# Opening orders of a float32 megakernel set anew on all five engines: first weight piece and mask ahead of row tiles 1 to 3

## The diff under test

Only the head of the five lists is set anew; the steps are the same ones, and from LX6 (SyncE), P8 (TensorE), X6 (ScalarE), R3 (VectorE) and XR6 (GpSimd) on all but a few stand as before. In the lists below "..." is the part that stands unchanged.

- SyncE: LW0.0 leads; LM0 is third; LW0.1 comes ahead of LX2; LX4 goes behind the masks; LW2.0, LW3.0 and LX5 go ahead of the store RS2, with RS0 ahead of it too.
- VectorE: CB0 and CM0 come right behind CA0.1, then W0.0 (which was GpSimd's), and only then the statistics SN1 and SN2. R0 moves far forward.
- GpSimd: takes W0.1, W0.2, W0.3, LN2.0, LN2.1, LN3.1, LN4.0 and W2.0, which were VectorE's.
- ScalarE: CA0.0 ahead of TC0.0; HB0.0.0 and HB0.0.1 early.
- TensorE: P1 ahead of TX2.1, P2 and P3 follow TX3.0, CP2, CP3 and TX4 among P4 to P8.

```diff
 (SyncE)
-    LX0 LX2 LM0 LX1 LX3 LW0.0 LW0.1 LM1 LX4 LW1.1 LW1.0 LM2 LM3 LI LW2.0 LK LY LX5 RS2 LW3.0 ST2 RS0 LX6 LX8 RS1 RS4
+    LW0.0 LX0 LM0 LX1 LW0.1 LX2 LM1 LX3 LW1.0 LW1.1 LM2 LM3 LK LY LX4 LW2.0 LI LW3.0 LX5 RS0 RS2 LX6 ST2 LX8 RS1
 ...
 (TensorE)
-    TX0.0 TX0.1 CP0 P0 TX1.0 TX1.1 CP1 TX2.0 TX2.1 P1 P2 CP2 TX3.0 P3 TX3.1 K P4 CP3 TX4.0 P5 TX4.1 P6 P7 P8 P9 P10
+    TX0.0 TX0.1 CP0 P0 TX1.0 TX1.1 TX2.0 CP1 P1 TX2.1 TX3.0 P2 P3 K P4 CP2 P5 CP3 TX3.1 P6 TX4.0 P7 TX4.1 P8 P9
 ...
 (ScalarE)
-    TC0.0 CA0.0 TC0.1 H4 H6 HB0.0.2 CA1.1 CA1.0 TC1.0 H2 H0 TC1.1 HB0.0.0 HB0.0.3 HB0.1.0 CA2.1 CA2.0 TC2.0 TC2.1
-    HB0.1.1 HB0.0.1 H1 TC3.0 H3 CA3.0 TC3.1 H5 HB0.7.0 H8 HB0.2.0 H7 X6 TC4.0 H10 TC4.1 H9 H11 BA6 TC5.0 X8 HB0.4.0
+    CA0.0 TC0.0 TC0.1 HB0.0.0 HB0.0.1 CA1.1 CA1.0 TC1.0 H0 TC1.1 TC2.0 H7 H6 HB0.0.3 H2 H1 H4 HB0.0.2 CA2.1
+    HB0.1.0 H5 TC3.0 CA2.0 TC2.1 CA3.0 HB0.1.1 H3 HB0.7.0 TC3.1 HB0.2.0 H8 X6 TC4.0 H10 TC4.1 H9 H11 BA6 TC5.0
 ...
 (VectorE)
-    SN0 SN2 LN0.0 CA0.1 SN1 CB0 CM0 SN3 W0.1 W0.2 W0.3 LN1.1 LN2.0 LN2.1 V4 CB1 CM1 SN4 V2 V0 R1 W1.1 LN3.0 LN3.1
-    CB2 VB0.0.2 LN4.1 VB0.0.0 VB0.0.3 CA3.1 LN4.0 CM2 V1 VB0.0.1 W2.0 QC3 V3 CB3 KD VB0.1.1 QC2 VB0.1.0 CM3 SN5 R2
-    R0 VB0.7.0 V5 V6 VB0.2.0 QC6 QC7 R3 T0.0.3 V8 LN5.0 V10 V7 T0.0.1 V9 T0.0.2 T0.0.4 QC12 VB0.4.0 QC14 V11 R4
+    SN0 LN0.0 CA0.1 CB0 CM0 W0.0 SN1 SN2 LN1.1 CB1 SN3 V0 CM1 R0 LN3.0 W1.1 VB0.0.0 V1 VB0.0.3 V2 R1 VB0.0.1 V6
+    CA3.1 SN4 CB2 CB3 VB0.0.2 KD VB0.1.1 R2 CM2 V4 VB0.1.0 V5 LN4.1 QC3 CM3 QC2 V3 SN5 VB0.7.0 VB0.2.0 QC6 QC7
+    R3 T0.0.3 V8 LN5.0 V10 V7 T0.0.1 V9 T0.0.2 T0.0.4 QC12 VB0.4.0 QC14 V11 R4 VB0.6.0 N6 QC13 R5 N7 R6 S3.2 N8
 ...
 (GpSimd)
-    SR0 LN0.1 SR2 SR1 W0.0 LN1.0 W1.0 SR4 SR3 W3.0 XR6 SR5 LN5.1 XR8 XR7 XR9 S3.1 XR11 XR10 S3.4 XR12 DT0.2 XR13
+    SR0 LN0.1 W0.1 W0.2 SR1 W0.3 LN1.0 SR2 LN2.0 LN2.1 SR3 W1.0 SR4 LN3.1 LN4.0 W2.0 W3.0 XR6 SR5 LN5.1 XR8 XR7
 ...
```

More of the change, by code:

```diff
@@ L125 @@
-    ST111 ST112 ST113 TS0 TS1
-    """,
-    """
-    TX0.0 TX0.1 CP0 P0 TX1.0 TX1.1 CP1 TX2.0 TX2.1 P1 P2 CP2 TX3.0 P3 TX3.1 K P4 CP3 TX4.0 P5 TX4.1 P6 P7 P8 P9 P10
-    P11 TX5.0 TX5.1 P12 BP6 P13 P14 P15 P16 BP7 BP8 P17 P18 BP9 P19 P20 P21 P22 P23 BP10 BP11 P24 P25 P26 P27 BP12
-    BP13 P28 P29 P30 P31 BP14 P32 P33 P34 P35 P36 P37 BP15 G0 P38 P39 P40 P41 P42 P43 P44 P45 P46 P47 P48 P49 P50
-    P51 P52 P53 P54 P55 P56 G1 P57 P58 E0.0.1 E0.1.1 E0.0.2 E0.1.2 E0.0.6 E0.1.6 E0.0.5 E0.1.5 E0.0.7 E0.1.7 E0.0.4
@@ L132 @@
[L132 to L136, removed]
@@ L137 @@
-    """,
-    """
-    TC0.0 CA0.0 TC0.1 H4 H6 HB0.0.2 CA1.1 CA1.0 TC1.0 H2 H0 TC1.1 HB0.0.0 HB0.0.3 HB0.1.0 CA2.1 CA2.0 TC2.0 TC2.1
-    HB0.1.1 HB0.0.1 H1 TC3.0 H3 CA3.0 TC3.1 H5 HB0.7.0 H8 HB0.2.0 H7 X6 TC4.0 H10 TC4.1 H9 H11 BA6 TC5.0 X8 HB0.4.0
-    X7 HB0.6.0 BC6 TC5.1 BA7 BA8 X9 BC7 BA9 H13 X10 BC9 BC8 H12 X11 H14 PB3.0 BA11 H15 PB4.0 HB0.3.0 BA10 H16 X12
-    X13 QS24 HB0.5.0 H20 H19 H17 BC10 H18 BC11 BA12 H22 BA13 QS26 X15 QS28 X14 H23 H25 BC12 H21 D0 H24 BA14 PB4.1
-    H27 QO30 H26 QS29 QS33 H28 H32 PB5.0 BA15 BC13 QS35 D1 BC14 H34 H31 QO37 QS36 H30 PB5.1 H33 H29 QS40 H36 PB6.0
@@ L144 @@
[L144 to L158, removed]
@@ L159 @@
-    """,
-    """
-    SN0 SN2 LN0.0 CA0.1 SN1 CB0 CM0 SN3 W0.1 W0.2 W0.3 LN1.1 LN2.0 LN2.1 V4 CB1 CM1 SN4 V2 V0 R1 W1.1 LN3.0 LN3.1
-    CB2 VB0.0.2 LN4.1 VB0.0.0 VB0.0.3 CA3.1 LN4.0 CM2 V1 VB0.0.1 W2.0 QC3 V3 CB3 KD VB0.1.1 QC2 VB0.1.0 CM3 SN5 R2
-    R0 VB0.7.0 V5 V6 VB0.2.0 QC6 QC7 R3 T0.0.3 V8 LN5.0 V10 V7 T0.0.1 V9 T0.0.2 T0.0.4 QC12 VB0.4.0 QC14 V11 R4
-    VB0.6.0 N6 QC13 R5 N7 R6 S3.2 N8 S3.3 QC15 R7 QC18 QC19 V12 N9 VB0.3.0 V13 V14 QC22 V15 QC23 BD V16 DT0.1 R8
-    PB3.1 GA0 DT0.4 S4.1 VB0.5.0 V17 V19 V18 S4.3 V20 S4.2 DT0.3 N10 S4.4 QC28 N11 VD0 V21 QC31 V23 V22 V26 N12 V25
@@ L166 @@
[L166 to L175, removed]
@@ L176 @@
-    VB1.6.2 VB1.6.3 QC64 S9.1 QC60 S9.4 QM60 V58 QC65 V56 V59 QM64 V57 S10.1 V60 QR64 QR60 QM66 V62 S10.2 QR66 V61
-    S10.3 S10.4 QM65 QC67 QR65 QM67 QR67 V63 QC70 V64 S11.1 V67 V68 S11.2 QC73 V65 QM70 QM72 QR70 V70 QM73 S11.4
-    QR72 QC74 QM74 V66 V69 QR73 QC77 QR74 QM77 QR77 V71 V75 V74 S12.3 S12.1 QM79 S12.2 QR79 QC80 V76 S12.4 V72 QM80
-    V73 QR80 UT1.1.0 UT1.1.1 VU1.1.0 VU1.1.1 UT1.3.0 QC83 UT1.3.1 QM83 UT1.2.1 QC84 QR83 UT1.2.0 VU1.5.1 QM84
-    UT1.4.0 UT1.4.1 QR84 QM85 VU1.2.0 QC86 VU1.2.1 VU1.6.1 QR85 VU1.6.0 QM86 VU1.5.0 VU1.7.1 VU1.4.0 QR86 EG1.0.0
@@ L181 @@
-    VU1.7.0 EG1.1.0 EA1.0.0 EG1.0.1 VU1.4.1 VB2.0.0 VU1.3.0 EG1.1.1 EG1.0.3 VU1.3.1 EA1.0.3 EA1.1.0 EA1.0.2 EA1.1.3
-    VB2.2.0 VB2.1.0 EA1.0.1 VB2.2.1 EA1.1.2 EA1.1.1 T2.1.1 T2.0.3 EG1.2.0 VB2.1.1 T2.1.3 VB2.0.1 EG1.3.0 EA1.2.0
-    EA1.3.0 T2.0.2 T2.1.4 T2.0.4 EG1.2.1 VB2.4.1 VB2.3.0 VB2.0.3 EG1.3.1 VB2.4.0 VB2.3.1 EG1.2.3 VB2.0.2 EA1.2.3
-    EG1.3.3 EA1.2.2 EA1.3.3 V78 VB2.2.2 EA1.2.1 VB2.1.2 EA1.3.1 EA1.3.2 T2.2.1 VB2.2.3 T2.3.1 VB2.1.3 V77 T2.3.3
-    T2.2.2 VB2.3.2 VB2.3.3 T2.3.2 T2.2.4 T2.3.4 VB2.4.2 VB2.4.3 V79 V80 VB2.5.0 VB2.5.1 VB2.5.2 VB2.5.3 V81 VB2.6.3
@@ L186 @@
-    VB2.6.0 QC88 V82 S13.1 V83 VB2.6.1 VB2.6.2 S13.2 V85 QC92 V84 QM88 QR88 S14.1 S13.3 S13.4 V86 S14.2 V92 V89 QC93
-    QM92 V90 V87 QM93 V88 QR92 QR93 S14.3 QM94 V93 QC95 S14.4 V91 QC98 QR94 S15.3 QM95 S15.2 QR95 QM100 QR100 QC101
-    V97 QM101 V94 QR101 V99 QC102 QM98 V96 V98 QR98 V95 QM102 S15.4 QC105 QM105 V100 QR105 QC108 QM107 V102 V101
-    QM108 QR108 QR107 QC111 QC112 QM111 QR111 QM112 QR112 QM113 TQ0 QR113 TM0 TQ1 TR0 TM1 TR1
-    """,
-    """
-    SR0 LN0.1 SR2 SR1 W0.0 LN1.0 W1.0 SR4 SR3 W3.0 XR6 SR5 LN5.1 XR8 XR7 XR9 S3.1 XR11 XR10 S3.4 XR12 DT0.2 XR13
@@ L193 @@
-    XR14 S5.4 XR15 S7.2 EG0.1.3 T1.0.1 T1.0.4 EG0.3.3 T1.2.1 S9.2 S11.3 EG1.1.3 T2.0.1 T2.1.2 T2.2.3 S15.1 QR102
+    LW0.0 LX0 LM0 LX1 LW0.1 LX2 LM1 LX3 LW1.0 LW1.1 LM2 LM3 LK LY LX4 LW2.0 LI LW3.0 LX5 RS0 RS2 LX6 ST2 LX8 RS1
+    RS4 LX7 LT6 ST6 ST3 RS3 ST12 LX9 LT7 LT8 LX10 ST7 LX11 ST13 RS5 ST14 RS6 LT9 ST15 LX13 LX12 RS8 DL0 LX14
+    ST19 ST23 RS7 LX15 LT10 ST18 LT11 ST22 LT12 RS9 DS0.0 DS0.1 DL1 RS11 RS10 ST28 ST25 ST31 ST30 LT13 DS1.0
+    DS1.1 ST32 LT14 DL2 ST37 ST35 LT15 RS12 ST39 DS2.0 DS2.1 RS13 DL3 ST44 ST38 ST42 DS3.0 DS3.1 LG8.1 ST49 ST45
@@ new lines @@
+    LG8.0 LU0.1.1 LU0.7.0 ST46 LU0.7.1 LU0.1.0 LE0.0.0 LU0.3.0 ST51 LU0.3.1 ST52 LD0.0.0 LD0.0.3 LU0.2.0 LD0.1.0
+    LU0.2.1 LD0.1.1 LD0.0.1 LD0.1.2 LE0.0.1 LE0.1.1 LE0.1.0 LD0.0.2 RS14 LE0.0.3 LD0.3.0 LE0.1.3 ST58 LD0.1.3
+    LD0.2.0 ST56 LE0.0.2 LE0.1.2 LE0.2.0 LD0.2.1 LE0.3.0 LD0.3.1 LD0.3.2 ST55 LD0.2.3 ST57 LG9.0 LE0.2.1 LD0.2.2
+    LB0 LB2 LE0.3.3 LE0.3.1 LE0.2.3 LE0.2.2 RS15 LB3 LD0.3.3 LG10.0 LE0.3.2 LG9.1 LR0 LR1 LR2 LG10.1 LB1 LR3
+    LG11.0 LB4 ST60 LR5 ST64 LR4 LG11.1 ST66 LB6 ST67 ST65 LB7 LR6 LB8 LB5 LB10 LB9 ST70 LR8 LR9 LR7 ST72 LG12.0
@@ new lines @@
+    LB12 LR10 LG12.1 ST73 LU1.1.0 LR11 LB11 LU1.1.1 ST77 LU1.7.0 ST74 LU1.7.1 LR13 LB14 LD1.0.0 LU1.3.0 LB13
+    LU1.3.1 ST80 ST79 LR12 LR14 LU1.2.0 LB15 LU1.2.1 LD1.0.1 LD1.1.0 LE1.0.0 LD1.1.2 LD1.1.1 LR15 LE1.1.0
+    LD1.1.3 LD1.0.3 LD1.0.2 LE1.0.1 LD1.3.0 LE1.1.1 LE1.0.3 LD1.2.0 LE1.1.3 LE1.0.2 ST83 ST84 LG13.0 LE1.1.2
+    LD1.2.2 LE1.3.0 LE1.2.0 LD1.3.1 LD1.2.1 LE1.3.1 LE1.2.1 LD1.3.3 LB19 LD1.3.2 LE1.2.3 LE1.3.3 LB16 ST85
+    LE1.2.2 LD1.2.3 LB17 LE1.3.2 LR16 LG13.1 ST86 LG14.0 LR19 LB18 LR18 LG14.1 LG15.0 LR20 ST88 LR17 ST92 LB20
@@ new lines @@
+    ST93 LG15.1 LB22 ST94 LB21 LR22 LR23 LR21 LB23 ST95 ST100 LR24 ST101 LB27 LB25 LB24 ST98 ST102 LB26 LR28
+    LR25 LR27 LB28 LR29 LR26 LB30 ST105 LR31 LB29 LR30 ST107 ST108 LB31 ST111 ST112 ST113 TS0 TS1
+    """,
+    """
+    TX0.0 TX0.1 CP0 P0 TX1.0 TX1.1 TX2.0 CP1 P1 TX2.1 TX3.0 P2 P3 K P4 CP2 P5 CP3 TX3.1 P6 TX4.0 P7 TX4.1 P8 P9
+    P10 P11 TX5.0 TX5.1 P12 BP6 P13 P14 P15 P16 BP7 BP8 P17 P18 BP9 P19 P20 P21 P22 P23 BP10 BP11 P24 P25 P26
+    P27 BP12 BP13 P28 P29 P30 P31 BP14 P32 P33 P34 P35 P36 P37 BP15 G0 P38 P39 P40 P41 P42 P43 P44 P45 P46 P47
@@ new lines @@
+    P48 P49 P50 P51 P52 P53 P54 P55 P56 G1 P57 P58 E0.0.1 E0.1.1 E0.0.2 E0.1.2 E0.0.6 E0.1.6 E0.0.5 E0.1.5
+    E0.0.7 E0.1.7 E0.0.4 E0.1.4 E0.0.3 E0.1.3 E0.2.1 E0.3.1 E0.2.2 E0.3.2 E0.2.6 E0.3.6 E0.2.5 E0.3.5 E0.2.7
+    E0.3.7 E0.2.4 E0.3.4 E0.2.3 E0.3.3 P59 P60 P61 P62 P63 P64 P65 P66 P67 P68 P69 P70 P71 P72 P73 P74 P75 P76
+    P77 P78 P79 P80 P81 P82 P83 P84 P85 P86 E1.0.1 E1.1.1 E1.0.2 E1.1.2 E1.0.6 E1.1.6 E1.0.5 E1.1.5 E1.0.7
+    E1.1.7 E1.0.4 E1.1.4 E1.0.3 E1.1.3 E1.2.1 E1.3.1 E1.2.2 E1.3.2 E1.2.6 E1.3.6 E1.2.5 E1.3.5 E1.2.7 E1.3.7
@@ new lines @@
+    E1.2.4 E1.3.4 E1.2.3 E1.3.3 P87 P88 P89 P90 P91 P92 P93 P94 P95 P96 P97 P98 P99 P100 P101 P102 P103 P104
+    P105 P106 P107 P108 P109 P110 P111 P112 P113 P114
+    """,
+    """
+    CA0.0 TC0.0 TC0.1 HB0.0.0 HB0.0.1 CA1.1 CA1.0 TC1.0 H0 TC1.1 TC2.0 H7 H6 HB0.0.3 H2 H1 H4 HB0.0.2 CA2.1
+    HB0.1.0 H5 TC3.0 CA2.0 TC2.1 CA3.0 HB0.1.1 H3 HB0.7.0 TC3.1 HB0.2.0 H8 X6 TC4.0 H10 TC4.1 H9 H11 BA6 TC5.0
+    X8 HB0.4.0 X7 HB0.6.0 BC6 TC5.1 BA7 BA8 X9 BC7 BA9 H13 X10 BC9 BC8 H12 X11 H14 PB3.0 BA11 H15 PB4.0 HB0.3.0
@@ new lines @@
```

(33 more changed lines are left out.)

19 lines of the change are left out of this document (added).

## What the kernel has to compute

```python
x = L0_attn_data                                   # (2, 1024, 1024) float32
xn = layernorm(x)
bm = mask.reshape(32, 32, 32, 32).sum(axis=(1, 3)) > 0     # one flag for each 32x32 block
w = (weight blocks) * bm
s = xn @ w.T + bias                                # masked linear layer
base = xn @ W_org.T
coeffs = softmax((xn.mean(axis=1) @ Wq.T) @ lora_keys.T / sqrt(128))
h = einsum('bsi,eir->bser', xn, lora_down)
delta = einsum('be,bser,ero->bso', coeffs, h, lora_up)
g = silu(base + delta)
out = x + s * g
```

## Baseline

| | us or share |
|---|---|
| time, three runs | 430.23, 430.11, 429.53 |
| span of the profiled execution | 427.9 |
| PE busy | 414.2 (97%) |
| DVE busy | 382.6 (89%) |
| ACT busy | 240.8 (56%) |
| POOL busy | 52.7 (12%) |

### Its profile

How to read it: one execution, slowest core, us unless ns; L and a number is a source line. 1 busy time by engine, 2 the same in 40 slices (tenths; PEclk the granted TensorE clock), 3 DMA queues, 4 the chain that set the end, 5 groups by cost and what they waited for, 6 DMA issues and landing times.

```text
span 427.9 us, 6112 instructions
## 1 busy us (share of the span) xinstructions
PE 414.2 (97%) x1857; PEld 336.1 (79%) x1857; DVE 382.6 (89%) x592; ACT 240.8 (56%) x427; POOL 52.7 (12%) x61
## 2 busy tenths in 40 slices
PE   6699999999999999999999999999999999999995
...
DVE  5789989999899999799999989889899999997556
...
PEclk9699999999999999999999999999999999999999
...
GB/s 299 408 409 185 125 146 303 312 225 288 221 306 313 300 289 163 364 379 303 295 382 268 61 123 196 170 369 360 295 368 371 352 100 124 94 227 236 189 249 162
DMA packets 45280, 110.51 MB, mean 258 GB/s; under 512 B 4928, under 2 KB 6208, under 8 KB 44480
## 3 DMA queue, kind: packets, MB, share of 16 engines
...
## 4 chain that ended last, share of the span: by engine, by line
PE 36%; DMA 6%; DVE 6%; issue 4%; ACT 2%; SPq 1%; DVEq 0%; ACTq 0%
PE psA L1011 12%; PE psA L1012 12%; PE psA L1013 12%; DMA b_hi<-d_dram 2%; DMA d_snaps<-d_dram 1%; DMA b_raw<-in_up_dram 1%; DMA s_in<-s_dram 1%; DMA xres<-in_x_nat_dram 1%; DVE cst L1509 1%; DVE a_lo L1394 1%; DVE b_lo L1394 1%; DVE b_raw L1404 1%; SPq L974 0%; DVE cst L1477 0%; ACT cst L1295 0%
## 5 line engine op out<-in xcount | busy, mean ns | idle before, releaser
L1011 PE MATMUL psA<-b_hi,a_hi 128*128 128x512 f32 (+1 forms) x444 | 173.4, 391 | 0.6 <-ACT snaps L1279 0.6
L1013 PE MATMUL psA<-b_hi,a_lo 128*128 128x512 f32 (+1 forms) x444 | 172.1, 388 | 0.0
L1012 PE MATMUL psA<-b_lo,a_hi 128*128 128x512 f32 (+1 forms) x444 | 172.0, 387 | 0.0
L1011 PEld LDWEIGHTS psA<-b_hi,a_hi 128*128 128x128 f32 x444 | 83.4, 188 | 18.4 <-ACT snaps L1279 1.3
L1013 PEld LDWEIGHTS psA<-b_hi,a_lo 128*128 128x128 f32 x444 | 83.4, 188 | 17.3
L1012 PEld LDWEIGHTS psA<-b_lo,a_hi 128*128 128x128 f32 x444 | 83.4, 188 | 16.4
L1394 DVE TENSOR_TENSOR b_lo<-b_raw,b_hi 128x512 fp32r<-128x512 f32 (+2 forms) x78 | 59.6, 790 | 0.2 <-ACT b_hi L1235 0.2
L1235 ACT ACTIVATE b_hi<-b_raw 128x512 fp32r<-128x512 f32 (+2 forms) x66 | 44.7, 716 | 20.4 <-DVE b_raw L1401 5.1
L1279 ACT ACTIVATE snaps<-psA 128x512 f32<-128x512 f32 x39 | 23.1, 591 | 39.6 <-PE psA L1013 39.6
L1221 ACT ACTIVATE a_hi<-s_raw 128x512 fp32r<-128x512 f32 x52 | 31.7, 623 | 15.3 <-DVE s_raw L1385 13.6
L1394 DVE TENSOR_TENSOR a_lo<-s_raw,a_hi 128x512 fp32r<-128x512 f32 x52 | 35.1, 689 | 1.0 <-ACT a_hi L1221 0.8
...
## 6 DMA issues: line engine op xcount, KB each, us to landing
...
```

What stands on the lines that cost most here:

```text
L1011: nc.tensor.matmul(ps, l_hi, r_hi, start=first, stop=False, skip_group_check=True)
L1012: nc.tensor.matmul(ps, l_hi, r_lo, start=False, stop=False, skip_group_check=True)
L1013: return nc.tensor.matmul(ps, l_lo, r_hi, start=False, stop=over, skip_group_check=True)
```

## Timing with the edit

Run time stayed within half a per cent, up by 0.45%.

The changed kernel takes 431.82 us (median of 15 runs, 429.51 to 434.4) beside 430.11 us (15 runs): ratio 1.0045, interval 1.0027 to 1.0064, so slower by about 1.9 us by the ratio and 1.7 us by the two medians. The forecast was 426.2 us.

A forecast was written before the change was run, and what follows sets the result against it. TensorE, busy 97% of the span, was taken to bound the kernel. P0's start 2.3 us earlier plus about 2 us from the clock made 4.3, expected net 3.9: 426.2 us, range 423.0 to 428.7.

The forecast's parts named there:

- Mask 0 arrives as before: Before P0: two megabytes are queued up to and with mask 0 in both orders, so it still lands at 9.32 us.
- P0 starts 2.3 us earlier: Opening: spread about 1.8 us earlier, first weight piece 0.69 us on VectorE for 1.05, so P0 starts near 12.1.
- About 2 us back from the clock during P0: P0: low clock cost about 3.1 us; a shorter pause returns about 2, as GpSimd's three 1.05 us pieces pace P0.
- Moving work to GpSimd offsets VectorE's extra steps: Ahead of P2 and P4: VectorE's row, weight and lo steps take back a few tenths; work moved to GpSimd offsets this.
- A gain is kept to the end: After the opening: net gain of 3.9 us stays to the end, because TensorE waits for almost nothing later.
- The way named for a slower result: P0 and P1: GpSimd's chain delays them, half clock costs 3.3 us, lo splits add a wait; about 431.5 us; slower 0.07.
- a wait added by reshuffled lo splits: Last item of the way to a slower result: reshuffled lo splits add a wait; no place or size given.

## Looking back

### Why the prediction was wrong

**The main cause.** The changed kernel is slower because the change gave GpSimd the 128x2048 mask multiply of weight quadrant B12. It ran from 37.40 to 41.42 us, and a lo split of quadrant B21 (VectorE's subtraction of the rounded part from the raw weights, both inputs in SBUF), begun at 37.83, was held for 3.45 us (4.67 instead of 1.22). TensorE waited 2.15 us for it ahead of P6, the seventh of its products P0, P1, ..., then ran most of P6 at the lower clock level, 1.58 us longer (4.42 for 2.84). That is 3.7 us, against a lead of 2.0 us at the start of P4, of which 0.7 us was transposes and a mask spread put behind P4; so P8 started 2.5 us later than before. With this multiply back on VectorE and the rest of the change kept, the split took 1.22 us, P6 did not wait and the kernel took 430.48 us, ratio 1.0003 (0.9979 to 1.0027) to the kernel before, where the whole change gave 1.0045 (1.0027 to 1.0064). With three quarters of the multiply left out and all orders kept, P8 started 3.77 us earlier (0.85 us of it already won at P4, ahead of the multiply) and the kernel took 428.19 us, ratio 0.9947 (0.9919 to 0.9976).

**Mask 0 arrives as before: right.** ScalarE began its count at 9.18 us where VectorE had begun at 9.32.

**P0 starts 2.3 us earlier: 1.5 us.** The forecast looked at the mask's path and left the first rows out. With half a weight quadrant ahead of row tile 0 in the queue, its statistics started at 6.70 us instead of 4.06 and its transposes at 9.75 instead of 8.04. VectorE then counted the mask 0.29 us later, and TensorE was still transposing, at the lower clock level, when the mask step was ready. With row tile 0 loaded first the statistics started at 4.17 and P0 at 12.08, as forecast; the kernel took 431.15 us, ratio 1.0009 (0.9985 to 1.0034), and P8 still started 1.36 us later than before the change. So the late rows cost about a microsecond beside the main cause.

**About 2 us back from the clock during P0: nothing.** P0 took 6.73 us for 6.66. The pause before the transposes grew to 2.92 us and the mean clock from 8 to 11 us was 0.65, where it had been 1.00, so the clock had again fallen ahead of P0. That this pause lowered it is not shown: with row tile 0 loaded first TensorE paused for 2.01 us at another place, ahead of the mask spread, and P0 still took 6.46 us.

**Moving work to GpSimd offsets VectorE's extra steps: wrong, and this is the step that turned the sign.** GpSimd's time was counted as free and VectorE's as saved. Up to the end of the lo split that P8 needs, VectorE was busy 37.42 us out of 46.84 before, and 38.25 out of 50.17 after. Of the 38.25 us, 4.95 are holds (3.45, 0.80 and 0.70 us above the free times of the three instructions), so its own work did shrink, by 4.12 us; holds and 2.50 us more of idling, most of it at the late first rows, took back 7.45: 3.33 us later in all. The forecast set the moved steps against the added ones and had no term for GpSimd holding VectorE up.

**What counts is how long VectorE is occupied, more than which wait shows it.** With the multiply back on VectorE the hold was gone, but its 2.29 us sat in the same queue: P7 and P8 waited 0.54 and 1.32 us, and the kernel gained nothing on the one before. With the multiply issued as four GpSimd instructions the one hold of 3.45 us became three of 0.86, 0.85 and 0.73: 431.36 us, ratio 1.0028 (1.0000 to 1.0055). In the old order this move alone gave a hold of about 3.1 us against 2.29 us saved, in a place where TensorE then waited 0.30 us; its ratio of 1.0019 (0.9990 to 1.0048) leaves open what it costs. By the traces it is the move together with the new order, which put a needed split right behind the multiply's start, that costs the time; the times do not show this by themselves.

**A gain is kept to the end: right in kind.** A step at about 100 us stood 2.66 us later and the span grew by 2.9; what the opening set was carried along, only it was a loss. It is not so in every execution: in the trace with three quarters of the multiply left out, the slowest of its ten runs, a lead of 3.7 us at 187 us over the changed kernel had shrunk to 0.5 us at the end.

**The way named for a slower result, GpSimd's chain and a low clock through P1, at about 431.5 us, had the time but not the place.** P1 ran at full clock (3.68 us for eight matmuls). Its last item, a wait added by reshuffled lo splits, did come, but it stood there without a size or a reason, and the wait came from the hold; that the time nearly agrees is luck.

**Row tile 0 first and the multiply cut together** brought the step near 100 us 5.06 us forward, about the sum of the two single effects (3.79 and 1.15), and gave 428.12 us, ratio 0.9936 (0.9911 to 0.9961). Why the time gained less than that step did is open; no run isolated the later waits.

**With the Trainium skill.** The Trainium skill, SBUF — State Buffer, section "Who interferes with whom", says that a VectorE instruction with two SBUF inputs contends with a GpSimd instruction that reads SBUF, as its second input comes through the read interface that the two share, and that a VectorE instruction with at most one SBUF input, outside the two-port modes, does not contend. Its section "SBUF: two separate sides" says that whichever of the two starts first has the shared ports for its whole instruction. The traces agree: the split with two SBUF inputs took 4.67 us for 1.22 and ended 1.1 us after GpSimd's multiply; with the multiply cut it was held only 0.85; and a split that read one input from PSUM took 0.67 us in the middle of GpSimd's next multiply (44.81, within 44.37 to 48.02). A row scaling, which reads one SBUF tensor and a statistic or two for each row, was held as well: 1.24 us for 0.54, begun at 23.52 beside a GpSimd multiply that ran from 22.56 to 24.47. In which mode it ran no trace shows.
